# A mask laid under the scores by a matmul: contracting 128 rows, all but one zero, in place of one

## The chip, the cores and the metric

The kernel runs on all 8 cores of one Trainium2 chip. A core has five engines that run side by side: TensorE (PE, its weight loads listed apart as PEld), VectorE (DVE), ScalarE (ACT), GpSimd (POOL) and SyncE (SP), which here only issues DMAs. The metric is the device time of the slowest core in microseconds; lower is better.

## The reference

Two transformer pieces follow each other, on x of shape (2, 2048, 512) and a context of shape (2, 77, 512).

```python
# piece 1: decoder layer, 16 heads of 32
x = layernorm(x + attention(x, x, x, mask) @ o_w + o_b)
x = layernorm(x + attention(x, ctx, ctx, None) @ co_w + co_b)
x = layernorm(x + relu(x @ lin1_w + lin1_b) @ lin2_w + lin2_b)
# piece 2: cross attention, 16 heads of 64
q = (x @ Wq + bq);  k = (ctx @ Wk + bk);  v = (ctx @ Wv + bv)
scores = q k^T / sqrt(64)
scores = where(context_mask == 0, -inf, scores)      # context_mask: (2, 77), ints
out = softmax(scores) v @ Wo + bo + x
out = layernorm(out)
```

The case is about piece 2, the last attention. Its context mask is the same for every query row and every head; it differs only along the 77 context positions.

## The kernel before

Each core has 512 query rows (SHARE) of one batch element, in T = 4 tiles of P = 128. Matrix products are made in three matmuls each (lines 117, 118, 119: high times low part, low times high, high times high), so operands exist as a hi and a lo tile. Each engine's instructions are written out by hand, one program per engine; they meet through semaphores. Nothing reorders them.

In the last part of the program (one Block) TensorE runs `join` (output product of the first attention), `cross` (first cross attention), `feed` (feed-forward), and `second` (the last attention). `Cross` is the class of both cross attentions; only `second` is masked.

A cross attention works in 16 blocks n = 4t + g, of tile t and four heads. `cross_order` lays the steps of a block behind one another with lags: the scores of block n, the transposes ("turn") of block n - 4, in the first eight steps a query product of the second half of the rows, then, for whole tiles, the products with the values ("weigh"), the output product ("out") and the layer norm. So in steps 0 to 8 queries stand ahead of the scores, in steps 9 to 11 transposes and value products, in 12 to 15 output products.

The scores of a block are 6 matmuls of 154 columns, in two groups of three, into one PSUM bank of 4 x 77 = 308 columns. In `second` a mask matmul stands ahead of them and opens the bank: `one_row` (1 row, 128 ones) is the stationary operand, `mask_row` (1 row, 4 x 77 values, 0 or -2^126) the moving one, so every query row gets the mask added (line 1239). Behind the scores VectorE takes the maximum (L1358) and negates it (L1361), ScalarE takes the exponentials (L1325), VectorE inverts the sums (L1352), GpSimd multiplies (L1402), TensorE transposes (L1255), ScalarE (L1334, even blocks and all from 8 on) or VectorE (L1372, odd blocks up to 7) copies the transposed weights out of PSUM. The transposes use two banks in turn, so transposes n need the copy of n - 2. Value products are L1274.

VectorE makes `mask_row` in `vector_mask` (L1203, four operations, one for each head's 77 columns) at about 236 us, ahead of the splits of the weights for the feed-forward (`ring.rest`, L176). GpSimd writes the constants of `second` in `gpsimd_zero`, amid the splits of the hidden activations (L1489). The third layer norm (`tail3`) is VectorE's next work behind the last of those splits: L1025 adds the product to the residual, L1027, L1029 and L1031 follow, GpSimd makes the reciprocal deviation (L1043, L1046), L1038 ends it, TensorE transposes the tile (L1054).

Of the kernel before, what the change touches and what calls it, by code (L numbers as in the profile page):

```python
# [18 lines left out]
F32 = mybir.dt.float32  # L19
F32R = mybir.dt.float32r  # L20
BF16 = mybir.dt.bfloat16
I32 = mybir.dt.int32
ALU = mybir.AluOpType
# [4 lines left out]
P = 128  # L28
# [13 lines left out]
CTX = 77  # L42
# [3 lines left out]
BIG = 2.0 ** 126  # L46
# [25 lines left out]
class Banks:  # L72
# [5 lines left out]
    def __init__(self, psum, ready, read):  # L78
        self.psum, self.ready, self.read = psum, ready, read
        self.at, self.fills, self.turn = {}, [0] * 8, 0  # L80
# [1028 lines left out]
class Cross:  # L1109


    def __init__(self, k, setup, name, heads, hd, context, before, tail, q_units, o_units, q_kb, at, kd_kb, sc_kb,
                 pt_kb, small_kb, mask_kb=None, amid=None, filler=None):
        self.k, self.setup, self.name, self.hd, self.context = k, setup, name, hd, context
        self.before, self.tail, self.q_units, self.o_units, self.masked = before, tail, q_units, o_units, mask_kb is not None
        self.ng, self.hg = heads * hd // P, P // hd
        self.gb = self.ng // 4


        self.filler = filler  # L1120
        self.order = lambda ahead=0: cross_order(self.gb, amid, ahead)
        self.scale = float(hd) ** -0.5
        self.q = k.halves_at(f"{name}_q", q_kb, [P, self.ng, SHARE])
        self.att = at
        self.kd = k.halves_at(f"{name}_kd", kd_kb, [P, self.ng, self.hg * CTX])
        self.sc = [k.at(f"{name}_weights{s}", sc_kb + 4.9375 * s, [P, heads, CTX]) for s in range(2)]
        self.pt = [k.at(f"{name}_weights_t{s}", pt_kb + 8 * s, [CTX, heads, P]) for s in range(2)]
        self.top, self.neg, self.sums, self.inverse = (
            k.at(f"{name}_{n}", small_kb + i / 4, [P, T * heads])
            for i, n in enumerate(("max", "neg_max", "sums", "inverse")))  # L1130
        self.zeroed, self.kd_hi, self.kd_split = (k.sem(f"{name}_kd_{n}") for n in ("zeroed", "hi", "split"))
        self.q_hi, self.maxed, self.negated, self.inverted, self.weighted, self.att_hi = (
            k.sem(f"{name}_{n}") for n in ("q_hi", "maxed", "negated", "inverted", "weighted", "att_hi"))
        if self.masked:
            self.one_row = k.at("one_row", mask_kb, [1, P], F32R)
            self.mask_i = k.at("context_mask", mask_kb + 0.5, [1, CTX], I32)
            self.mask_row = k.at("mask_row", mask_kb + 0.8125, [1, 4, CTX], F32R)
            self.mask_in, self.mask_made = k.sem("context_mask_in"), k.sem("mask_row_made")

    def plan(self):  # L1140
# [29 lines left out]
    def gpsimd_zero(self, pool):  # L1170
        for h in self.kd:
            pool.memset(h[:, :, :].bitcast(F32), 0.0).then_inc(self.zeroed, 1)
        if self.masked:
            pool.memset(self.one_row[:, :].bitcast(F32), 1.0).then_inc(self.zeroed, 1)

    def blocks(self, h):

# [21 lines left out]

    def vector_mask(self, dve):  # L1200
        dve.wait_ge(self.mask_in, 16)
        for h in range(4):
            dve.tensor_scalar(self.mask_row[:, h, :], self.mask_i[:, :], 0.0, -BIG, ALU.is_equal,  # L1203
                              ALU.mult).then_inc(self.mask_made, 1)

    def query(self, pe, o, half):
# [21 lines left out]
    def tensor(self, pe):  # L1228
        k, banks, name = self.k, self.k.banks, self.name
        pe.wait_ge(self.kd_split, self.hg)  # L1230
        if self.masked:
            pe.wait_ge(self.mask_made, 4)
            pe.wait_ge(self.zeroed, 3)
        for what, n in self.order():
            if what == "score":
                t, g = divmod(n, 4)
                out = banks.claim(pe, f"{name}_s{n}")
                if self.masked:
                    pe.matmul(out[:, 0:4 * CTX], self.one_row[:, :],  # L1239
                              self.mask_row[:, :, :].rearrange("p h n -> p (h n)"), start=True, stop=False)  # L1240
                for m in range(self.gb):
                    o = g * self.gb + m
                    if t % 2 == 0:
                        q = f"{name}_q{o}_{t // 2}"
                        pe.wait_ge(banks.read_of(q), banks.drained(q))
                    cols = slice(m * self.hg * CTX, (m + 1) * self.hg * CTX)
                    last = product(pe, out[:, cols], [h[:, o, t * P:(t + 1) * P] for h in self.q],
                                   [h[:, o, :] for h in self.kd], not self.masked, m == self.gb - 1)
                last.then_inc(banks.ready, 1)
            elif what == "turn":  # L1250
                t, g = divmod(n, 4)
                out = banks.claim(pe, f"{name}_p{n}")
                pe.wait_ge(self.weighted, n + 1)
                for h in range(4):
                    last = pe.transpose(out[0:CTX, h * P:(h + 1) * P], self.sc[t % 2][:, g * 4 + h, :],  # L1255
                                        self.setup.ident[:, :])
                last.then_inc(banks.ready, 1)
            elif what == "query":
                self.query(pe, n, 1)
            elif what == "key":  # L1260
                self.filler.tensor_k(pe, (n,))
            elif what == "weigh":
                t, b = n
                if t == 0:
                    for u in range(len(self.context.v_units)):
                        v = f"{self.context.name}_v{u}"
                        pe.wait_ge(banks.read_of(v), banks.drained(v))
                for g in range(4):
                    pe.wait_ge(banks.read_of(f"{name}_p{4 * t + g}"), banks.drained(f"{name}_p{4 * t + g}"))
                out = banks.claim(pe, f"{name}_o{t}{b}")  # L1270
                for o in range(4):
                    for h in range(self.hg):
                        head = (b * 4 + o) * self.hg + h
                        last = pe.matmul(out[h * self.hd:(h + 1) * self.hd, o * P:(o + 1) * P],  # L1274
                                         self.context.v[:, head * self.hd:(head + 1) * self.hd],
                                         self.pt[t % 2][:, head, :], start=True, stop=True)
                last.then_inc(banks.ready, 1)
            elif what == "flip" and self.filler:
                if n[0] == T - 2:
                    self.filler.tensor_v(pe)  # L1280
                if n[0] < T - 1:
                    self.tail.turn(pe, n[0])
            elif what == "out":
                t, piece = n
                out = banks.claim(pe, self.tail.y(t)) if piece == 0 else banks.bank(self.tail.y(t))
                b, end = piece // 2, 2 * self.gb - 1
                pe.wait_ge(banks.read_of(f"{name}_o{t}{b}"), banks.drained(f"{name}_o{t}{b}"))
                w = k.ring.of(self.o_units[b])
                for c in range(piece % 2 * 2, piece % 2 * 2 + 2):
                    if t == 0:  # L1290
                        k.ring.wait_split(pe, self.o_units[b], c)
                    last = product(pe, out, [h[:, b * KC + c, t * P:(t + 1) * P] for h in self.att],
                                   [h[:, c, :] for h in w], piece == 0 and c == 0, piece == end and c == KC - 1)
                if piece == end:
                    last.then_inc(banks.ready, 1)
# [197 lines left out]
def build(nc, a, out):  # L1493
    with ExitStack() as ctx:
        k = Core(nc, ctx, a, out)
# [7 lines left out]
            for n, w in (("stats", 6), ("mean_var", 2), ("var_eps", 1), ("rstd", 1)))  # L1503
# [31 lines left out]
        second = Cross(k, setup, "second", H1, HD1, c1, tail3, tail4, ["q1_0", "q1_1"], ["o1_0", "o1_1"], 62,  # L1535
                       k.halves_at("second_att", 94, [P, 8, SHARE]), 132, 142, 0, 126, 43,
                       amid={o: (("query", o),) for o in range(8)})
# [149 lines left out]
        with nc.Block() as block:  # L1687
# [68 lines left out]
            def _(dve):  # L1756
# [11 lines left out]
                tail2.vector_turned(dve, T - 2)  # L1768
                tail2.vector_turned(dve, T - 1)
                c1.vector_v(dve)  # L1770
                second.vector_mask(dve)
                for name in ("lin1_2", "lin1_3", "lin2_0", "lin2_1", "lin2_2", "lin2_3", "q1_0"):
                    ring.rest(dve, name)
                tail3.vector_all(dve)
                for o in range(second.ng):
                    second.vector_q(dve, o, 0)
# [122 lines left out]
```

## Time and profile before

| | |
|---|---|
| runs, us | 420.66, 420.71, 453.5; median 420.71 |
| span of the profiled execution, slowest core (core 2) | 416.7 us |
| what lies between that span and the median of the runs | 4.0 us |
| spans of the 8 cores | 412.2 to 416.7 us |
| TensorE busy | 355.2 us (85%) |
| TensorE weight loads | 282.7 us (68%) |
| VectorE, ScalarE, GpSimd busy | 235.9, 199.5, 157.4 us |

The profiled execution's own time is given by its span alone. Engines overlap, so the busy times do not add up to the span. A matmul's listed duration reaches over the start of the next; the distance between two starts tells what it keeps TensorE from.

### The profile page before, as it was taken

The page shows a single profiled execution, that of the slowest core. Times are in us where ns is not written, and L with a number is a line of the kernel's source. Part 1 is how long each engine was busy: PE and PEld are TensorE (multiplying, and loading weights), DVE is VectorE, ACT ScalarE, POOL GpSimd, SP SyncE. Part 2 cuts the span into 40 slices and gives each one's busy share as a digit, 9 for nine tenths or more (in the row PEclk, how much of TensorE's full clock was granted, in tenths as well). Part 3 has the DMA queues.
Part 4 walks back from the last instruction along what each step waited for, and adds up shares of the span by engine and source line. Part 5 has one row for each costly group of instructions (what it writes and reads, how often), then busy time and mean ns, then how long its engine had stood idle before and what let it go on. Part 6 is the DMA issues. An engine that isn't in the chain of part 4 may idle for free.

```text
span 416.7 us, 6608 instructions; the slowest of 8 cores (412.2 to 416.7 us)
## 1 busy us (share of the span) xinstructions
PE 355.2 (85%) x2334; PEld 282.7 (68%) x2334; DVE 235.9 (57%) x524; ACT 199.5 (48%) x603; POOL 157.4 (38%) x173
## 2 busy tenths in 40 slices
PE   0769974799998287997989999999997799999993
PEld 0656853667665256996764988888886698877872
DVE  2585333789996068459667565262228734574455
ACT  3653302689996111577830476752221436565510
POOL 1002220015364354348623499750002643573212
PEclk9996996699999599999989999999999999999998
DMA  7996999533050110093300252222222020000001
GB/s 207 321 344 208 212 228 232 196 104 76 2 204 2 43 41 1 2 326 127 130 2 30 102 179 101 101 103 105 96 102 101 1 102 2 0 2 1 28 27 50
DMA packets 9097, 44.14 MB, mean 106 GB/s; under 512 B 1352, under 2 KB 1480, under 8 KB 4962
## 3 DMA queue, kind: packets, MB, share of 16 engines
q1 hardware_dynamic: 8770, 42.08, 32.6%
q0 software_dynamic: 288, 1.57, 1.2%
q8 instruction: 21, 0.34, 0.4%
q14 instruction: 18, 0.15, 0.1%
HBM read 37.09 MB, written 1.05 MB: 92 GB/s over the span
## 4 chain that ended last, share of the span: by engine, by line
PE 50%; DVE 9%; POOL 3%; issue 2%; ACT 1%; POOLq 0%; DVEq 0%; ACTq 0%
PE psum L117 14%; PE psum L118 13%; PE psum L119 13%; PE psum L1255 3%; PE psum L1274 2%; POOL var_eps L1043 2%; DVE stats L1027 2%; PE psum L611 2%; PE psum L623 2%; DVE stream L1025 2%; DVE stream L1038 1%; POOL rstd L1046 1%; PE psum L1239 1%; PE psum L1054 1%; DVE x_t_lo L1066 1%
## 5 line engine op out<-in xcount | busy, mean ns | idle before, releaser
L176 DVE TENSOR_TENSOR weights_lo<-weights_raw,weights_hi 128x512 fp32r<-128x512 f32 x36 | 33.4, 988 | 47.1 <-ACT weights_hi L168 47.1
L176 POOL TENSOR_TENSOR weights_lo<-weights_raw,weights_hi 128x512 fp32r<-128x512 f32 x36 | 46.0, 1291 | 32.4 <-ACT weights_hi L168 19.0
L117 PE MATMUL psum<-x_t_hi,weights_lo 128*128 128x256 f32 (+1 forms) x176 | 56.3, 320 | 0.0
L118 PE MATMUL psum<-x_t_lo,weights_hi 128*128 128x256 f32 (+1 forms) x176 | 55.1, 313 | 0.0
L119 PE MATMUL psum<-x_t_hi,weights_hi 128*128 128x256 f32 (+1 forms) x176 | 54.9, 312 | 0.0
L168 ACT ACTIVATE weights_hi<-weights_raw 128x512 fp32r<-128x512 f32 x56 | 31.2, 621 | 46.8 <-PE psum L119 28.3
L735 ACT ACTIVATE weights<-weights,scaled_min 128x384 f32<-128x384 f32 x64 | 38.8, 607 | 20.4 <-DVE scaled_min L728 19.7
L1043 POOL TENSOR_SCALAR var_eps<-mean_var 128x1 f32<-128x1 f32 x16 | 12.7, 793 | 87.3 <-DVE mean_var L1029 87.3
L728 DVE CUSTOM_DVE_ANT_0 weights<-psum,mask_bias 128x384 f32<-128x384 f32 x64 | 33.7, 546 | 10.4 <-PE psum L686 10.4
L692 PE MATMUL psum<-ident,weights 128*128 128x128 f32 x192 | 34.7, 292 | 2.7 <-ACT weights L735 2.7
L686 PE MATMUL psum<-k_stack,q_stack 96*128 96x384 f32 x64 | 30.0, 478 | 7.9 <-issue 7.3
L117 PEld LDWEIGHTS psum<-x_t_hi,weights_lo 128*128 128x128 f32 x176 | 33.1, 188 | 2.5
L118 PEld LDWEIGHTS psum<-x_t_lo,weights_hi 128*128 128x128 f32 x176 | 33.3, 189 | 2.0
L119 PEld LDWEIGHTS psum<-x_t_hi,weights_hi 128*128 128x128 f32 x176 | 33.0, 187 | 2.2
L692 PEld LDWEIGHTS psum<-ident,weights 128*128 128x128 f32 x192 | 26.6, 150 | 5.7 <-issue 3.9
L1060 ACT ACTIVATE x_t_hi<-psum 128x512 fp32r<-128x512 f32 x12 | 7.2, 597 | 46.8 <-PE psum L1054 46.8
L794 DVE COPY weights_t<-psum 128x384 f32<-128x384 f32 x48 | 26.5, 553 | 3.5 <-PE psum L692 3.4
L1325 ACT ACTIVATE second_weights<-psum,second_neg_max 128x77 f32<-128x77 f32 x64 | 19.9, 324 | 17.5 <-DVE second_neg_max L1361 17.5
L686 PEld LDWEIGHTS psum<-k_stack,q_stack 96*128 96x128 f32 x64 | 13.6, 215 | 17.9 <-issue 15.1
L117 PE MATMUL psum<-weights_hi,hidden_lo 128*128 128x512 f32 x64 | 25.5, 399 | 0.0
L119 PE MATMUL psum<-weights_hi,hidden_hi 128*128 128x512 f32 x64 | 25.4, 396 | 0.0
L118 PE MATMUL psum<-weights_lo,hidden_hi 128*128 128x512 f32 x64 | 25.4, 396 | 0.0
(168 smaller groups left out, 869.3 us busy)
## 6 DMA issues: line engine op xcount, KB each, us to landing
weights_raw<-in_weights SPq DMA_DIRECT2D x20, 1024.0 KB, 5.9
mask<-in_mask_blocks SPq DMA_DIRECT2D x4, 1024.0 KB, 16.0
q_stack<-query_chunks_hi SPq DMA_DIRECT2D x8, 256.0 KB, 10.5
v_raw<-in_weights SPq DMA_DIRECT2D x2, 1024.0 KB, 11.4
k_stack<-key_chunks_hi SPq DMA_DIRECT2D x8, 192.0 KB, 8.9
own_x_t<-in_x_t SPq DMA_DIRECT2D x1, 1024.0 KB, 6.7
ck_raw<-in_weights SPq DMA_DIRECT2D x1, 1024.0 KB, 22.1
cv_raw<-in_weights SPq DMA_DIRECT2D x1, 1024.0 KB, 24.9
```

The costliest lines, as they stand in the source:

```text
L117: pe.matmul(out, w[1], x[0], start=first, stop=False)
L118: pe.matmul(out, w[0], x[1], start=False, stop=False)
L119: return pe.matmul(out, w[0], x[0], start=False, stop=last)
L168: eng.activation(hi, src, ACT.Copy).then_inc(self.hi_done[s % 2], 1)
L176: eng.tensor_tensor(self.halves[s % 2][1][:, c, :], self.raw[u % 2][:, c, :], self.halves[s % 2][0][:, c, :].bitcast(F32), ALU.subtract).t ...
L686: pe.matmul(out[:, 0:WIN], proj.q[j][0:3 * HD0, o, qt * P:(qt + 1) * P], proj.keys[j][0:3 * HD0, o, :], start=True, stop=True).then_inc(ba ...
L692: last = pe.transpose(out[:, c * P:(c + 1) * P], self.weights[:, n % SLOTS, c * P:(c + 1) * P], ident[:, :])
L728: dve.tensor_tensor_reduce(self.weights[:, n % SLOTS, :], banks.bank(f"s{n}")[:, 0:WIN], self.proj.bias[:, qt, :], -self.SCALE, 3.0e38, AL ...
L735: act.activation(self.weights[:, n % SLOTS, :], self.weights[:, n % SLOTS, :], ACT.Exp, bias=self.low[:, n:n + 1], scale=-1.0, accum_out=s ...
L794: dve.tensor_copy(self.moved_to(n), src).then_inc(banks.read_of(f"t{n}"), 1)
L1043: pool.tensor_scalar(self.var_eps[t][:, :], self.mean_var[t][:, 1:2], EPS, None, ALU.add).then_inc(self.eps_added, 1)
L1325: last = act.activation(self.sc[t % 2][:, g * 4 + h, :], banks.bank(f"{name}_s{n}")[:, h * CTX:(h + 1) * CTX], ACT.Exp, bias=self.neg[:, c ...
```

## The change

`one_row` becomes a 128 x 128 tile of ones and `mask_row` 128 rows high. GpSimd sets all of `mask_row` to zero first (one memset more), VectorE writes the mask into its row 0 only. The mask matmul then contracts 128 rows, 127 of which add zero. Since VectorE now must come after GpSimd's memset, `vector_mask` moves behind the splits.

```diff
@@ Cross.__init__ @@
-            self.one_row = k.at("one_row", mask_kb, [1, P], F32R)
+            self.one_row = k.at("one_row", mask_kb, [P, P], F32R)
             self.mask_i = k.at("context_mask", mask_kb + 0.5, [1, CTX], I32)
-            self.mask_row = k.at("mask_row", mask_kb + 0.8125, [1, 4, CTX], F32R)
+            self.mask_row = k.at("mask_row", mask_kb + 0.8125, [P, 4, CTX], F32R)
@@ gpsimd_zero @@
             pool.memset(self.one_row[:, :].bitcast(F32), 1.0).then_inc(self.zeroed, 1)
+            pool.memset(self.mask_row[:, :, :].bitcast(F32), 0.0).then_inc(self.zeroed, 1)
@@ vector_mask @@
         dve.wait_ge(self.mask_in, 16)
+        dve.wait_ge(self.zeroed, 4)
         for h in range(4):
-            dve.tensor_scalar(self.mask_row[:, h, :], self.mask_i[:, :], 0.0, -BIG, ALU.is_equal,
+            dve.tensor_scalar(self.mask_row[0:1, h, :], self.mask_i[:, :], 0.0, -BIG, ALU.is_equal,
                               ALU.mult).then_inc(self.mask_made, 1)
@@ tensor @@
             pe.wait_ge(self.mask_made, 4)
-            pe.wait_ge(self.zeroed, 3)
+            pe.wait_ge(self.zeroed, 4)
@@ block.vector @@
                 c1.vector_v(dve)
-                second.vector_mask(dve)
                 for name in ("lin1_2", "lin1_3", "lin2_0", "lin2_1", "lin2_2", "lin2_3", "q1_0"):
                     ring.rest(dve, name)
+                second.vector_mask(dve)
                 tail3.vector_all(dve)
```

On VectorE, between the values of the context (L645) and the third layer norm (L1025), before:

```order
L645 TENSOR_TENSOR c_values<-psum,c_v_row 77x512 x2
L1203 TENSOR_SCALAR mask_row<-context_mask 1x77 x4
L176 TENSOR_TENSOR weights_lo_52<-weights_raw_49,weights_hi_51 128x512 x4
L176 TENSOR_TENSOR weights_lo_54<-weights_raw_50,weights_hi_53 128x512 x4
...
L176 TENSOR_TENSOR weights_lo_52<-weights_raw_49,weights_hi_51 128x512 x4
L1025 TENSOR_TENSOR stream<-psum,stream 128x512
L1027 BN_STATS stats_55<-stream 128x6
```

and with the change:

```order
L645 TENSOR_TENSOR c_values<-psum,c_v_row 77x512 x2
L176 TENSOR_TENSOR weights_lo_52<-weights_raw_49,weights_hi_51 128x512 x4
L176 TENSOR_TENSOR weights_lo_54<-weights_raw_50,weights_hi_53 128x512 x4
...
L176 TENSOR_TENSOR weights_lo_52<-weights_raw_49,weights_hi_51 128x512 x4
L1205 TENSOR_SCALAR mask_row<-context_mask 1x77 x4
L1025 TENSOR_TENSOR stream<-psum,stream 128x512
L1027 BN_STATS stats_55<-stream 128x6
```

The four mask operations now stand behind all seven units of splits and directly ahead of the third layer norm's first operation.

On GpSimd, amid the splits of the hidden activations, with the change (before, the row of L1175 is missing, and `one_row` is 1x128):

```order
L1491 TENSOR_TENSOR hidden_lo<-hidden_raw,hidden_hi 128x512 x2
L1172 MEMSET second_kd_hi 128x1232
L1172 MEMSET second_kd_lo 128x1232
L1174 MEMSET one_row 128x128
L1175 MEMSET mask_row 128x308
L1491 TENSOR_TENSOR hidden_lo<-hidden_raw,hidden_hi 128x512 x6
```

One memset is added, ahead of six splits. TensorE's order is unchanged.

## Rows read from the trace of the kernel before

**Rows 1.** The page, its first line.

```profile
span 416.7 us, 6608 instructions; the slowest of 8 cores (412.2 to 416.7 us)
```

**Rows 2.** Stretch of blocks 5-7: us; busy PE, PEld, DVE, ACT, POOL; clock; DMA.

```profile
353.60:362.70 9.10, 9.10 (x70) 8.22 (x69) 4.89 (x16) 6.06 (x31) 4.46 (x5) 1.00 0.00 0
```

**Rows 3.** Timeline, TensorE, block 0: start us, duration us, instruction.

```profile
339.87 0.28 PE L119 MATMUL psum<-x_t_hi,weights_hi 128*128 128x256 f32 x1
340.08 0.41 PE L1239 MATMUL psum<-mask_row,one_row 1*128 1x308 f32 x1
340.42 0.34 PE L117 MATMUL psum<-second_kd_hi,second_q_lo 128*128 128x154 f32 x1
340.59 0.28 PE L118 MATMUL psum<-second_kd_lo,second_q_hi 128*128 128x154 f32 x1
340.70 0.27 PE L119 MATMUL psum<-second_kd_hi,second_q_hi 128*128 128x154 f32 x1
```

**Rows 4.** Timeline, TensorE's weight loads, block 0.

```profile
340.08 0.18 PEld L1239 LDWEIGHTS psum<-mask_row,one_row 1*128 1x128 f32 x1
340.41 0.19 PEld L117 LDWEIGHTS psum<-second_kd_hi,second_q_lo 128*128 128x128 f32 x1 [0.15 <-issue]
```

**Rows 5.** Timeline, TensorE, first cross attention, query to scores.

```profile
181.47 0.28 PE L119 MATMUL psum<-x_t_hi,weights_hi 128*128 128x256 f32 x1
181.59 0.31 PE L117 MATMUL psum<-cross_kd_hi,cross_q_lo 128*128 128x308 f32 x1
181.73 0.30 PE L118 MATMUL psum<-cross_kd_lo,cross_q_hi 128*128 128x308 f32 x1
```

**Rows 6.** Timeline, TensorE, first cross attention, scores behind transposes.

```profile
188.90 0.60 PE L1255 MATMUL psum<-ident,cross_weights 128*77 128x128 f32 x4
189.25 0.39 PE L117 MATMUL psum<-cross_kd_hi,cross_q_lo 128*128 128x308 f32 x1
189.48 0.30 PE L118 MATMUL psum<-cross_kd_lo,cross_q_hi 128*128 128x308 f32 x1
```

**Rows 7.** Timeline, TensorE, blocks 8 to 11 (brackets: idle before).

```profile
363.77 0.60 PE L1255 MATMUL psum<-ident,second_weights 128*77 128x128 f32 x4
364.30 0.40 PE L1239 MATMUL psum<-mask_row,one_row 1*128 1x308 f32 x1
365.37 0.66 PE L1255 MATMUL psum<-ident,second_weights 128*77 128x128 f32 x4
370.01 0.66 PE L1255 MATMUL psum<-ident,second_weights 128*77 128x128 f32 x4 [0.20 <-DVE second_weights_t L1372]
```

**Rows 8.** Timeline, VectorE, the copies of transposes 3 and 5.

```profile
364.65 0.66 DVE L1372 COPY second_weights_t<-psum 77x512 f32<-77x512 f32 x1
369.31 0.65 DVE L1372 COPY second_weights_t<-psum 77x512 f32<-77x512 f32 x1
```

**Rows 9.** Timeline, VectorE, mask operations; start of third layer norm.

```profile
236.17 1.38 DVE L1203 TENSOR_SCALAR mask_row<-context_mask 1x77 fp32r<-1x77 int32 x2
236.28 2.52 DVE L1203 TENSOR_SCALAR mask_row<-context_mask 1x77 fp32r<-1x77 int32 x2
...
310.44 2.50 DVE L176 TENSOR_TENSOR weights_lo<-weights_raw,weights_hi 128x512 fp32r<-128x512 f32 x4 [8.75 <-ACT weights_hi L168]
312.86 0.69 DVE L1025 TENSOR_TENSOR stream<-psum,stream 128x512 f32<-128x512 f32 x1
```

**Rows 10.** Timeline, TensorE, end of tile 0's product; transposes.

```profile
312.09 0.39 PE L119 MATMUL psum<-weights_hi,hidden_hi 128*128 128x512 f32 x1
...
317.01 0.63 PE L1054 MATMUL psum<-ident,stream 128*128 128x128 f32 x4 [1.71 <-DVE stream L1038]
```

**Rows 11.** GpSimd: memset among the groups by line; then two timeline rows.

```profile
L1172 POOL MEMSET second_kd_lo<- 128x1232 f32 x1 | 1.1, 1132 | 0.0
...
263.38 1.28 POOL L1489 TENSOR_TENSOR hidden_lo<-hidden_raw,hidden_hi 128x512 fp32r<-128x512 f32 x1 [0.89 <-ACT hidden_raw L1480]
...
314.57 0.78 POOL L1043 TENSOR_SCALAR var_eps<-mean_var 128x1 f32<-128x1 f32 x1 [35.89 <-DVE mean_var L1029]
```

## The prediction

> **What bounds the kernel now.** I read the page first: the span is 416.7 us [rows 1]. Then the busy time by stretch: in the second attention TensorE is busy for all of the 9.10 us that three blocks take, at a granted clock of 1.00, VectorE for 4.89 and ScalarE for 6.06 [rows 2]. Then TensorE's instructions in order of time. The sixteen mask matmuls, one per block of four heads, are all there, and from 340 to 395 us TensorE stands still only twice, once ahead of transposes 7, for 0.20 us [rows 7], and once right behind; so whatever TensorE does less in this stretch ends the kernel earlier, unless another engine takes over. (A matmul's distance to the next start is what it really occupies, since the ends overlap.)
>
> In the queries 128x256 matmuls start 0.12 us apart, the 128x154 scores 0.11 us (340.59 to 340.70). Around the mask this breaks: 0.21 us from the last query matmul to the mask matmul, 0.34 from it to the first score, 0.17 to the second [rows 3]. Together 0.72 us. The weight load tells why: ordinary loads start together with the matmul ahead of their own; the load that follows the mask's starts at 340.41, after 0.15 us of idle, practically with its matmul (340.42) [rows 3, 4]. Nothing is overlapped where the used part of the array changes from 128 rows to one and back. The same pattern stands in the blocks of odd tiles, where TensorE waits for no query ahead of its scores, so I don't put it down to a wait.
>
> **The change, part by part.** (1) The mask matmul contracts 128 rows over 308 columns. The trace has exactly this shape, between exactly these neighbours, in the first cross attention: 181.47, 181.59, 181.73, that is 0.12 us after the query matmul, and 0.14 until the next [rows 5]. A full-height mask should stand 0.12 behind the query, give way after 0.14, and the first score after 0.11: 0.37 us where 0.72 are spent, a gain of 0.35 us. That holds for nine blocks (0 to 8), behind queries, and for the four (12 to 15) behind output products, where the three distances look alike: 13 by 0.35 = 4.55 us. Blocks 9 and 11 come behind transposes. The mask now starts 0.53 us after the four transposes began (363.77 to 364.30) [rows 7], and then the 0.34 and 0.17 follow: 1.04. In the cross attention a 128x308 matmul starts 0.35 after the four transposes began and takes 0.23 in first place [rows 6]: 0.35 + 0.23 + 0.11 = 0.69, gain 0.35 each, 0.70 in all. For block 10, behind the products with the values (64 columns wide, so the first pitch behind them is taken as 0.23 too), I count only what lies behind its start: 0.34 + 0.17 now, 0.23 + 0.11 then, so 0.17. TensorE's work shrinks by 4.55 + 0.70 + 0.17 = 5.4 us.
>
> Bounds: nothing, if rows do not matter; and if the mask matmul cost nothing at all beyond its neighbours' usual 0.12 + 0.11, then 16 by 0.49 = 7.8 us. I take 5.4, since the row of the same shape is the nearest there is.
>
> The Trainium skill has rules on both sides. In "TensorE: Matmul & The Clock Gate", section "Why this matters for your kernels", a single matmul of K=32 takes the same time as K=128, and its section "LDWEIGHTS (loading the stationary operand)" makes the load depend on columns alone. By them this part is worth 0 and the time 0.44 us longer, a result that stands among the rivals. The trace agrees with the second (0.18 against 0.19 us) [rows 4]; on the first it shows 0.34 against 0.14 us at the same 308 columns [rows 3, 5].
>
> (2) What of it is given back. Blocks 9 to 11 run without queries between them, and VectorE is then late. Transposes 5 (at 365.37) need the bank whose copy VectorE ends at 364.65 + 0.66 = 365.31 [rows 7, 8]; that copy stands behind the reduction of block 8 and does not move when block 9's mask gets shorter. So block 9 gives 0.06 instead of 0.35. Transposes 7 (370.01) already wait 0.20 us for the copy of 369.31 [rows 7, 8], which stands behind the reduction of block 10, so block 11 gives nothing, its 0.35 becomes wait: that wait grows to about 0.55. Lost: 0.29 + 0.35 = 0.64. In the other blocks the copy of the bank lies further ahead of the transposes than the shortening goes. TensorE's net is 5.4 - 0.64 = 4.8 us.
>
> (3) VectorE's four mask operations move from 236 us, where VectorE had nothing due, to the end of the last split ahead of the third layer norm. There they are in the way: the split starts at 310.44 and lasts 2.50, and the sum of tile 0 starts at 312.86, with no idle, although TensorE's last matmul for it started at 312.09 and lasts 0.39, ending 312.48 [rows 9, 10]. TensorE then waits 1.71 us for this chain (317.01) [rows 10] and again at every later tile, so the delay goes through whole. Its size: the first two operations start 0.11 us apart, later ones take 2.52/2 = 1.26 us [rows 9]. The slow ones ran beside GpSimd's elementwise work; at 312.9 GpSimd has stood idle for tens of microseconds (35.89 us before 314.57) [rows 11]. So I take 4 by 0.11 = 0.44 us; bounds 0.44 and 0.11 + 3 by 1.26 = 3.9 us. Below 0.44 a reason is missing, since VectorE is already the late one.
>
> (4) GpSimd's added memset. A 128x1232 one takes 1.13 us, so 308 columns cost at most that, and by their share 0.3 us [rows 11]. Making the row of ones 128 partitions high is put at nothing, as the width stays. Behind them stand the splits of the hidden activations, and these have caught up with their source by 263.38, ahead of which GpSimd idles 0.89 us [rows 11]. TensorE reads them only in the second half of the feed-forward. If this cover were gone, it would cost the 0.3 us. The zero wait raised from 3 to 4 on TensorE and the new one on VectorE are met long before they are asked for.
>
> Sum: -4.8 + 0.44 = -4.4 us: the span goes from 416.7 to 412.3. The median of the runs, 420.71, is 4.0 us above the profiled span, and I leave those 4.0 as they are: 416.3 us. That is 1%, half of the 2% that a measurement of this kernel can about tell from no change.
>
> **Rivals.** *Rows do not matter.* The 0.35 belong to the mask matmul's place: it opens the bank, and two groups of products accumulate on it. For it: the weight loads of one row and of 128 take 0.18 and 0.19 us, so neither seems to care for rows [rows 4]; against it: the load that loses its overlap on both sides, and 128x308 matmuls that open banks at 0.14 us. TensorE gains 0, the mask operations cost 0.44: 421.2 us.
>
> *The softmax chain eats more.* In blocks 9 to 12 VectorE, ScalarE and GpSimd have little room, and from block 4 on the step shrinks from 3.03 (9.10/3) to 2.68 us. If half of the 4.8 goes, 420.7 - 2.4 + 0.4 = 418.7. Against it: a third and more of the time is free on each of them [rows 2].
>
> *The mask operations at their slow price, in front of the layer norm: the slower side.* If 1.26 us belongs to the operation (one partition, integers in) and not to GpSimd beside it, the third layer norm starts 3.9 us later. For it: three of four took it; against it: the first did not, and GpSimd is idle now. It decides for slower from the point where TensorE gives back less than 3.9/16 = 0.24 us per mask matmul. With only the exit gained, 16 by 0.17 = 2.7, the time is 421.9; with my full 4.8 it is 419.8.
>
> *More than forecast*, towards the 7.8 of the bound: 413.3.
>
> **How the numbers follow.** Forecast 0.70; softmax chain 0.10; rows do not matter 0.12; slow mask operations 0.05, of which 0.03 at 419.8 and 0.02 slower than before; more 0.03. Predicted time 416.3. Its own uncertainty is about a microsecond either way (distances read to 0.01 us, sixteen times, and the 4.0 around the span). Range 415.2 to 420.0: it takes in the forecast, the softmax rival and 419.8, 0.83 in all. Faster by over 2% means under 412.3: 0.02. Slower by over 2%, above 429.1, no case reaches: 0.01. Within 2%: 0.97.
>
> **What would show it.** The mask matmul about 0.30 us long instead of 0.40, 0.12 behind its query matmul and 0.14 ahead of the next, its weight load no longer at its own start. Steps of blocks 4 to 8 of 2.68 us instead of 3.03. The wait of transposes 7 near 0.55 us. The four mask operations inside about half a microsecond at 312.9, and the sum of tile 0 that much later. What would make it wrong: distances around the mask that stay as they are, mask operations of over a microsecond, or new waits of TensorE in blocks 4 to 8 or 12 to 15.

## The result and the profile after

| | before | changed |
|---|---|---|
| median of the runs, us | 420.38 (6 runs) | 416.12 (6 runs) |
| lowest, us | 418.02 | 415.64 |
| ratio, 95% interval | 1 | 0.9918 (0.9894 to 0.9943) |
| profiled span, slowest core, us | 416.7 | 414.1 |

The kernel became faster by 0.8%: 3.4 us by the ratio, 4.3 by the medians. The forecast was 416.3 us. A second measurement beside other kernels gave 0.991 (0.9876 to 0.9943). (The ratio leaves out disturbed runs, such as the one of 453.5 us; the medians do not.) The profiled span came out at 414.1 us, 1.8 above the 412.3 that the prediction adds up to; why the median met the forecast all the same stands in the point-by-point part.

The page of the changed kernel (core 3, its slowest), its first line and the granted clock in 40 slices of the span (10.4 us each; a digit is the clock in tenths of full speed, and 9 stands for 90% or more):

```profile
span 414.1 us, 6610 instructions; the slowest of 8 cores (410.2 to 414.1 us)
PEclk9985996689999889999989999999998999999998
```

Around the mask of block 0, TensorE in order of time (start us, duration us, instruction), which answers to [rows 3]:

```profile
342.00 0.28 PE L119 MATMUL psum<-x_t_hi,weights_hi 128*128 128x256 f32 x1
342.11 0.31 PE L1241 MATMUL psum<-mask_row,one_row 128*128 128x308 f32 x1
342.26 0.24 PE L117 MATMUL psum<-second_kd_hi,second_q_lo 128*128 128x154 f32 x1
342.33 0.27 PE L118 MATMUL psum<-second_kd_lo,second_q_hi 128*128 128x154 f32 x1
342.44 0.27 PE L119 MATMUL psum<-second_kd_hi,second_q_hi 128*128 128x154 f32 x1
```

and its weight loads, which answer to [rows 4]:

```profile
342.00 0.19 PEld L1241 LDWEIGHTS psum<-mask_row,one_row 128*128 128x128 f32 x1
342.12 0.19 PEld L117 LDWEIGHTS psum<-second_kd_hi,second_q_lo 128*128 128x128 f32 x1
```

From the last query matmul the mask matmul now stands 0.11 us away instead of 0.21, gives way after 0.15 instead of 0.34, and the first score after 0.07 instead of 0.17: 0.33 us where 0.72 were spent. The mask's weight load starts at 342.00, together with the query matmul ahead of its own; the first score's weight load starts at 342.12, beside the mask matmul (342.11) and ahead of its own (342.26). The overlap is there again. The matmul is also 0.31 us long instead of 0.41, at the same 308 columns.

In blocks 8 to 11, which answer to [rows 7]:

```profile
362.40 0.60 PE L1257 MATMUL psum<-ident,second_weights 128*77 128x128 f32 x4
362.75 0.39 PE L1241 MATMUL psum<-mask_row,one_row 128*128 128x308 f32 x1
...
364.18 0.66 PE L1257 MATMUL psum<-ident,second_weights 128*77 128x128 f32 x4 [0.41 <-DVE second_weights_t L1374]
...
368.84 0.66 PE L1257 MATMUL psum<-ident,second_weights 128*77 128x128 f32 x4 [0.80 <-DVE second_weights_t L1374]
369.87 1.09 PE L1276 MATMUL psum<-second_weights_t,c_values 77*64 77x128 f32 x16 [0.36 <-DVE second_att_lo L1384]
```

The mask stands 0.35 us behind the start of the four transposes, where it was 0.53. But ahead of transposes 5 TensorE now waits 0.41 us, and ahead of transposes 7 0.80 instead of 0.20, both for VectorE's copies. The wait ahead of the value products, the last row, is as long as before:

```profile
371.04 1.09 PE L1274 MATMUL psum<-second_weights_t,c_values 77*64 77x128 f32 x16 [0.36 <-DVE second_att_lo L1382]
```

The copy for transposes 5 did not keep its place behind block 8. VectorE's negation of block 8's maxima stands ahead of it. Before (core 2), with GpSimd's multiplication done before it begins:

```profile
363.35 0.69 POOL L1402 TENSOR_TENSOR second_weights<-second_weights,second_inverse 128x308 f32<-128x308 f32 x1
364.48 0.17 DVE L1361 TENSOR_SCALAR second_neg_max<-second_max 128x4 f32<-128x4 f32 x1
```

and changed (core 3):

```profile
362.74 0.70 POOL L1404 TENSOR_TENSOR second_weights<-second_weights,second_inverse 128x308 f32<-128x308 f32 x1
363.11 0.36 DVE L1363 TENSOR_SCALAR second_neg_max<-second_max 128x4 f32<-128x4 f32 x1
```

With the shorter blocks the negation begins while GpSimd still multiplies, and it ends at 363.47, just behind GpSimd at 363.44: 0.36 us in place of 0.17. At block 10 it takes 0.75 instead of 0.54, and again ends with GpSimd's instruction (368.13 and 368.10). Counted from the transposes ahead of them (4 and 6), both copies come 0.2 us later for it.

Ahead of the third layer norm, VectorE, which answers to [rows 9]:

```profile
311.32 2.50 DVE L176 TENSOR_TENSOR weights_lo<-weights_raw,weights_hi 128x512 fp32r<-128x512 f32 x4 [8.75 <-ACT weights_hi L168]
313.74 0.51 DVE L1205 TENSOR_SCALAR mask_row<-context_mask 1x77 fp32r<-1x77 int32 x4
314.18 0.67 DVE L1025 TENSOR_TENSOR stream<-psum,stream 128x512 f32<-128x512 f32 x1
```

The split starts at 311.32; the sum of tile 0 2.86 us later, where it was 2.42. The four mask operations take the 0.44 between. TensorE on the same core (core 3), which answers to [rows 10]:

```profile
318.31 1.04 PE L1054 MATMUL psum<-ident,stream 128*128 128x128 f32 x4 [2.14 <-DVE stream L1038]
319.01 0.77 PE L117 MATMUL psum<-weights_hi,hidden_lo 128*128 128x512 f32 x1
319.58 0.63 PE L118 MATMUL psum<-weights_lo,hidden_hi 128*128 128x512 f32 x1
320.01 0.63 PE L119 MATMUL psum<-weights_hi,hidden_hi 128*128 128x512 f32 x1
```

It waits 2.14 us instead of 1.71. And the four transposes take 1.04 us instead of 0.63, the 128x512 matmuls behind them start 0.43 us apart, not 0.23. The stretch behind, as busy time by stretch (us; PE, PEld, DVE, ACT, POOL; clock; DMA), shows a granted clock of 0.50, that is 1.2 GHz of 2.4:

```profile
320.00:321.00 1.00, 1.00 (x4) 0.79 (x3) 0.50 (x1) 0.00 (x0) 0.92 (x2) 0.50 0.00 0
```

Core 2 of the same execution had the same wait, and kept its clock:

```profile
315.77 0.63 PE L1054 MATMUL psum<-ident,stream 128*128 128x128 f32 x4 [2.14 <-DVE stream L1038]
316.15 0.48 PE L117 MATMUL psum<-weights_hi,hidden_lo 128*128 128x512 f32 x1
```

**A finer measure than the runs.** The spans of the cores differ by up to 6 us in one profiled execution (410.9 to 416.8 us in run 6 below), and all of that arises before VectorE's last split ahead of the third layer norm starts; from there to the end all cores agree within 0.1 or 0.2 us, unless the clock falls. So I set the kernels side by side by that stretch (from the start of that split to the end), read from the eight cores of each profile. The last column counts the cores where the clock fell, at the third layer norm (N) or in the second attention (A).

```
kernel           split->sum  sum->mask 0  mask 0->15  ->end   whole, clock kept   clock fell
before              2.42        27.2         43.8      32.9        106.3            none of 8
changed             2.85        27.15        39.3      32.6        101.9            102.8: 5 N
```

Sum to mask 0 becomes 27.9 where the clock fell. The change is worth 106.3 - 101.9 = 4.4 us on the three cores that kept their clock and 3.5 on the other five. The stretch says nothing of what lies before it.

### The profile page after: what moved, and what is told of

It reads as the page before. It is cut to its first block, busy times and chain, and to the rows that moved or that the text cites. A ratio compares the mean times of both kernels' runs of the same rounds, so it can differ in the third digit from the quotient of the medians.

```text
span 414.1 us, 6610 instructions; the slowest of 8 cores (410.2 to 414.1 us)
## 1 busy us (share of the span) xinstructions
PE 353.0 (85%) x2334; PEld 285.2 (69%) x2334; DVE 232.9 (56%) x524; ACT 199.6 (48%) x603; POOL 157.8 (38%) x174
## 4 chain that ended last, share of the span: by engine, by line
PE 50%; DVE 9%; POOL 3%; issue 2%; ACT 1%; POOLq 0%; DVEq 0%; ACTq 0%
PE psum L117 14%; PE psum L119 13%; PE psum L118 13%; PE psum L1257 3%; PE psum L1276 2%; POOL var_eps L1043 2%; PE psum L611 2%; PE psum L623 2%; DVE stream L1038 2%; DVE stats L1027 2%; DVE stream L1025 1%; POOL rstd L1046 1%; PE psum L1054 1%; ACT cross_weights L1327 1%; PE psum L1241 1%
## 5 line engine op out<-in xcount | busy, mean ns | idle before, releaser
L176 DVE TENSOR_TENSOR weights_lo<-weights_raw,weights_hi 128x512 fp32r<-128x512 f32 x36 | 32.3, 959 | 52.6 <-ACT weights_hi L168 52.6
```

The costliest lines, as they stand in the source:

```text
L176: eng.tensor_tensor(self.halves[s % 2][1][:, c, :], self.raw[u % 2][:, c, :], self.halves[s % 2][0][:, c, :].bitcast(F32), ALU.subtract).t ...
```

## The experiments

Twelve kernels, in three groups of four; the kernels of a group shared the runs of before. Edits are to the changed kernel, unless another is named.

**1. The changed kernel again.** No edit.

> The changed kernel once more, beside the three others, as their measure: ratio to before 0.992 (0.989 to 0.994). By the theory TensorE's wait ahead of the third layer norm's first transposes is 2.14 us on every core, and on several cores, not all, the granted clock is at half for about 3 us behind it.

Measured: 0.991 (0.9876 to 0.9943). The wait is 2.14 us on all eight cores, as expected; but here the clock fell behind it on all eight, where several were expected: whole stretch 102.7 us.

**2. Mask operations earlier.**

```diff
-                for name in (..., "lin2_3", "q1_0"):
+                for name in (..., "lin2_3"):
                     ring.rest(dve, name)
                 second.vector_mask(dve)
+                ring.rest(dve, "q1_0")
```

> The mask stays 128 rows high, but VectorE makes it ahead of the split of q1_0 instead of behind it, where it idles 8.7 us. Theory: the wait ahead of the first transposes returns from 2.14 to 1.71 us, the clock stays at full on all eight cores, and the kernel gains 0.44 us everywhere and 0.75 more on the cores whose clock fell: 1.0 to 1.2 us under the changed kernel, ratio to before 0.989. Rival (the clock falls by chance, whatever the wait): 0.44 us, and some cores still show the half clock in that place.

Measured: 0.9906 (0.9875 to 0.9938). The runs alone do not tell it from run 1. The stretch does: 101.5 us against 102.7, which is 1.2 us, where 1.0 to 1.2 were expected. On core 0, the mask operations (durations min/median/max, first and last start) and the first transposes:

```profile
L1205 DVE TENSOR_SCALAR mask_row<-context_mask x4: 180/182/185, 301.8 to 302.2; 1x77 fp32r<-1x77 int32 x4
317.23 0.63 PE L1054 MATMUL psum<-ident,stream 128*128 128x128 f32 x4 [1.71 <-DVE stream L1038]
```

The wait is 1.71 us again and the transposes take 0.63. No core lost its clock at the layer norm. One did in the second attention, and came to 103.0 us.

**3. Only the move: the old one-row mask, made late.** Before, with `second.vector_mask(dve)` behind all the splits.

> The old one-row mask, with only the move of VectorE's four mask operations to the place behind the last split. Theory: slower than before by 0.44 us of wait, and by 0.75 us more where the clock falls, in all 0.4 to 1.2 us, ratio 1.001 to 1.003, with the distances 0.21, 0.34, 0.17 around the mask matmul as before. Rival (the move costs nothing that matters): ratio 1.000.

Measured: 1.0017 (0.9992 to 1.0043), which includes 1, so the runs alone do not show a loss. The stretch does: 106.7 us on two cores, 107.5 on the six whose clock fell, against 106.3: +0.4 and +1.2, as the theory had it.

**4. The one-row mask closes the bank.** Before, with the mask matmul taken from its place ahead of the scores (not shown in the diff) and put behind them; the first score opens the bank.

```diff
+                    last = product(..., m == 0, m == self.gb - 1 and not self.masked)
+                if self.masked:
+                    last = pe.matmul(out[:, 0:4 * CTX], self.one_row[:, :],
+                                     self.mask_row[...], start=False, stop=True)
```

> The old one-row mask, made where it was, but its matmul stands behind the six score matmuls and closes the bank, instead of opening it. Theory (the change from 128 rows to one and back costs): the distances around it stay near 0.2 us ahead and 0.34 and 0.17 behind, the time stays that of before, ratio 0.998 to 1.002. Rival (the place costs: it opens the bank and two groups accumulate on it): mask matmul 0.14 us from its neighbours, 4 to 5 us gained, ratio 0.990.

Measured: 0.9977 (0.9947 to 1.0008); stretch 105.8 us on all cores. TensorE in order of time, at one block:

```profile
353.96 0.28 PE L118 MATMUL psum<-second_kd_lo,second_q_hi 128*128 128x154 f32 x1
354.07 0.27 PE L119 MATMUL psum<-second_kd_hi,second_q_hi 128*128 128x154 f32 x1
354.27 0.40 PE L1247 MATMUL psum<-mask_row,one_row 1*128 1x308 f32 x1
354.60 0.66 PE L1255 MATMUL psum<-ident,second_weights 128*77 128x128 f32 x4
```

The scores are 0.11 us apart, the mask stands 0.20 behind the last of them, and the next instruction 0.33 behind the mask. The penalty moved along with the one row. Of 4.4 us the new place gave 0.5. The rival that the opening of the bank costs falls.

**5 and 6. Masks 32 and 64 rows high.** Run 2 with `one_row` and `mask_row` of 32 and of 64 rows.

> Early mask operations, one_row and mask_row 32 rows high. Theory (any height that the 128-row matmuls around it do not share breaks the overlap): mask matmul 0.40 us long and distances 0.21, 0.34, 0.17 as with one row, time near before (ratio 0.998 to 1.002). Rival (only one row is slow, say because of a single partition's reads): distances of the 128-row mask, ratio 0.989.

> The same with 64 rows. Theory: as 32 rows, distances 0.21, 0.34, 0.17 and ratio near 1.000, unless the penalty shrinks with height; rival (price falls with height): something between, ratio about 0.995.

Measured: 1.0021 (1.0003 to 1.0038) and 1.0003 (0.9976 to 1.0029), stretches 106.3 and 106.4 us. 64 rows, TensorE:

```profile
353.40 0.28 PE L119 MATMUL psum<-x_t_hi,weights_hi 128*128 128x256 f32 x1
353.61 0.40 PE L1241 MATMUL psum<-mask_row,one_row 64*128 64x308 f32 x1
353.94 0.34 PE L117 MATMUL psum<-second_kd_hi,second_q_lo 128*128 128x154 f32 x1
354.12 0.28 PE L118 MATMUL psum<-second_kd_lo,second_q_hi 128*128 128x154 f32 x1
```

0.21, 0.33, 0.18: the distances of one row. With 32 rows they are 0.21, 0.34 and 0.18. Up to 64 rows the price does not shrink with height. The ratio of 32 rows lies just above 1, with a stretch that is that of before; what the runs differ by there was not followed up.

**7. 96 rows.** The same with 96.

> The same with 96 rows. Here the theory is open: the 96-row matmuls of the first attention and the 77-row ones of the value products stand beside 128-row ones. If the array is used in halves and quarters of its height, 96 rows take the whole of it, and the distances are those of 128 rows, 0.12, 0.14, 0.07, ratio 0.989. If any height other than 128 breaks the overlap, distances as with one row and ratio 1.000.

Measured: 0.9917 (0.9889 to 0.9945), stretch 101.6 us (seven cores; one lost its clock in the second attention, 103.1).

```profile
353.74 0.28 PE L119 MATMUL psum<-x_t_hi,weights_hi 128*128 128x256 f32 x1
353.85 0.31 PE L1241 MATMUL psum<-mask_row,one_row 96*128 96x308 f32 x1
354.00 0.24 PE L117 MATMUL psum<-second_kd_hi,second_q_lo 128*128 128x154 f32 x1
354.07 0.28 PE L118 MATMUL psum<-second_kd_lo,second_q_hi 128*128 128x154 f32 x1
```

0.11, 0.15, 0.07: the distances of 128 rows. So it is not a difference in rows as such; between 64 and 96 the mask matmul joins its neighbours. The Trainium skill, "TensorEngine Tiling (Array Packing)", section "Tiling Modes", lists tiles that are 32, 64 or 128 rows high and says: "Changing tiling mode (not just tile) drains the TensorE". The runs agree in where the price begins: 1, 32 and 64 rows pay about 0.39 us each time, 96 and 128 do not. That what is paid is a drain, no run here shows by itself.

**8. No mask matmul.** Run 2 without it; the scores are not masked.

> The sixteen mask matmuls are left out (so the scores are not masked), the mask operations stay, early. It prices the mask matmul as a whole. Theory: per block 0.14 us less than full_early at most, since 0.33 us from query to second score becomes 0.23; in blocks 9 to 11 nothing, as VectorE's copies end the waits there: 13 by 0.10 to 0.14, so 1.3 to 1.8 us under full_early, ratio 0.985. Rival (TensorE's saving is swallowed by the softmax chain in all blocks): as full_early, 0.989.

Measured: 0.9878 (0.9839 to 0.9917); stretch 100.0 us on five cores, 101.6 on three whose clock fell in the second attention. So, as the theory had it, the full-height mask matmuls cost 1.5 us in all, and the one-row ones 106.3 - 100.0 = 6.3. Who waited for whom in the second attention, core 0 (us in total, times, longest; core 2, which kept its clock, shows the same):

```profile
PE psum L1254 <- DVE second_weights_t L1371: 1.9, 2, 1.1
PE psum L1273 <- DVE second_att_lo L1381: 0.4, 1, 0.4
```

The waits for the copies grow from 1.2 us (0.41 + 0.80) to 1.9: part of a shorter TensorE is again taken by VectorE.

**9. Mask operations twice.** VectorE makes the mask twice in the late place.

> The changed kernel, but VectorE makes the mask twice in the late place (eight operations instead of four). Theory (the wait of TensorE ahead of the third layer norm brings the clock down): wait 2.14 + 0.44 to 0.6 = 2.6 to 2.7 us, clock at half behind it on all or nearly all cores, 0.5 to 1.2 us over the changed kernel, ratio to before 0.994. Rival (the clock is chance): some cores as before, 0.5 us over.

Measured: 0.9925 (0.9906 to 0.9944). The first transposes on core 0:

```profile
317.16 1.08 PE L1054 MATMUL psum<-ident,stream 128*128 128x128 f32 x4 [2.69 <-DVE stream L1038]
```

The wait is 2.69 us as expected, but the clock fell on six of eight cores, no more than at 2.14. Stretch 102.5 us (two cores) and 103.1 (six): 0.6 us over the changed kernel where the clock was kept, 0.3 where it fell, as the fall costs less here, 0.6 us. So a longer wait did not bring more falls, and this run does not decide between the theory and its rival.

**10. ScalarE takes the copies.** `n >= LAST_MOVES` becomes `n >= (3 if self.masked else LAST_MOVES)` in `scalar` and `vector`.

> The changed kernel, with the copies of transposes 3, 5 and 7 of the last attention moved from VectorE to ScalarE. Theory (VectorE's copies end the two waits of 0.41 and 0.80 us at transposes 5 and 7): both waits go or nearly go; the wait ahead of the value products (0.36) may stay, since it hangs on VectorE too, or shrink. Gain 0.8 to 1.5 us on the changed kernel, ratio to before 0.989. Rival (ScalarE or GpSimd is as late, or the wait moves to the value products): gain under 0.3 us.

Measured: 0.9923 (0.99 to 0.9946), which the runs do not tell from the changed kernel; stretch 101.2 us (clock kept, two cores) against 101.9 for the changed kernel, 102.1 where the clock fell at the layer norm, 103.7 on one core where it fell twice. All waits of TensorE in the second attention, core 1:

```profile
PE psum L1276 <- DVE second_att_lo L1384: 1.4, 1, 1.4
```

Both waits for copies are gone and the one ahead of the value products grew from 0.36 to 1.4 us. The sum fell by only 0.2, though the distance from mask 0 to 15 fell by 0.6. Neither side had the size: the gain in the stretch is 0.7 us, not 0.8 to 1.5 and not under 0.3.

**11. Both.** Runs 2 and 10 together.

> Early mask operations and the copies by ScalarE together. If both gains hold apart from each other: 1.2 + 1.2 = 2.4 us under the changed kernel, ratio to before 0.986.

Measured: 0.9898 (0.9878 to 0.9918), median 414.21 us, the lowest of its group. Clock kept: 100.8 us (four cores). On the other four the clock fell in the second attention, behind the long wait: 102.4 us. Core 0, the value products and the stretch behind (busy times, clock 0.59):

```profile
362.83 1.09 PE L1276 MATMUL psum<-second_weights_t,c_values 77*64 77x128 f32 x16 [1.35 <-DVE second_att_lo L1384]
364.00:367.00 3.00, 3.00 (x11) 2.53 (x12) 0.37 (x1) 1.78 (x8) 2.02 (x3) 0.59 0.01 3
```

So where the clock was kept this is 1.1 us less than the changed kernel (101.9 to 100.8), and where it fell 0.4 less (102.8 to 102.4), since this fall costs 1.6. The 2.4 us that were expected did not come: at best it is 2.0 (102.8 to 100.8), and behind the longer wait the clock fell on half of the cores. The interval overlaps that of the changed kernel: the runs do not show that this version beats it.

**12. ScalarE's copies in both attentions.** `LAST_MOVES = 3`.

> The same, and in the first cross attention too the copies of the odd transposes from 3 on go to ScalarE, where TensorE waits 1.9 us for VectorE's copies before. If these waits go: another 1 to 1.9 us, ratio 0.982. Rival: ScalarE splits weights there and is late in turn, no gain.

Measured: 0.9911 (0.989 to 0.9932), stretch 100.9 us on one core, 102.4 on seven. The first cross attention lies ahead of that stretch. There the 1.9 us of waits for copies went, but TensorE then waits 1.0 us for VectorE ahead of the value products, and stands idle 1.4 us with nothing in the profile that it waited for. From the first score to the last value product it takes 47.1 us instead of 47.4 on the cores that kept their clock there: 0.3 us gained, where 1 to 1.9 were expected, and nothing that the runs show. The rival (no gain) was nearer, but for another reason: the waits are for VectorE, not for ScalarE.

## Why the prediction was right, point by point

- **Mask matmul as a 128x308 one** (0.35 us per block): right in kind and short in size, 0.39, since the first score gives way after 0.07 and not 0.11; the steps of blocks 4 to 7 came to 2.63 us, not 2.68. Behind output products the first distance is 0.33 us before and 0.23 after, not like the one behind queries, but it falls by the same 0.10. Blocks 9 and 11 also gave 0.39 in TensorE's own work (0.35 + 0.23 + 0.07 = 0.65 of 1.04), block 10 0.2. That makes 13 by 0.39 + 0.78 + 0.2 = 6.0 instead of 5.4 us. The whole of the 1-row penalty was the change of height (runs 4 to 7).
- **Given back to VectorE's copies** (0.64 us): mis-sized, at about 1.2. TensorE's idle times there went from 0.20 + 0.36 to 0.41 + 0.80 + 0.36, which is 1.0 more. By starts, from transposes 4 to 5 it is 1.78 us where 1.60 less the 0.39 were due, so 0.57 lost, and ahead of transposes 7 0.60 more. The prediction had 0.29 and 0.35: it let both copies keep their distance from the blocks ahead of them, and they came 0.2 us later, behind negations that now ended with GpSimd's instruction. That GpSimd holds them up is read from the rows (on core 2 before and core 3 changed, every negation of the second attention that takes 0.20 us or more ends 0.02 to 0.03 us behind an instruction of GpSimd); it was not tried by a run. Run 10 shows that the copies ended these waits.
- Net of the two, 4.8 forecast and 4.8 measured: 4.4 between masks 0 and 15 (43.77 - 39.34), 0.3 behind, 0.1 ahead of mask 0. The two misses cancelled, which is luck.
- **Four mask operations in front of the layer norm** (0.44 us): right, 2.42 to 2.85 on every core; the first and the last start 0.4 us apart, 181 ns each (run 2 shows the same operations with nobody waiting for them).
- **"The delay goes through whole"**: this step missed. It went through whole and brought the clock down behind it. TensorE stood idle 2.14 us instead of 1.71, and on 5 of 8 cores (8 of 8 in run 1) the transposes and some 3 us of matmuls ran at 1.2 GHz, for 0.8 us more. Run 3 shows it without the high mask, run 2 shows it gone. The forecast of 4.4 us is met on the cores that kept their clock (4.4) and is 0.9 too high on the others (3.5), and the kernel's time is that of the slowest core.
- **"I leave those 4.0 as they are"**: that 416.12 lies so near to 416.3 is luck in part. In all 164 executions on record with both numbers, the time is 1.8 us (1.75 to 1.86) above the span of the slowest core. The other 2.2 us of the 4.0 were the difference between one execution of before and the median of three. The changed kernel's median lies 2.0 above its profiled span, not 4.0. In run 1's group, where before ran 34 times, its median is 418.9 us; from there the same 4.4 us lead to 414.5, and the changed kernel's median there is 415.5: 1.0 above, close to the 0.9 of the missed step.
- **GpSimd's memset** (0.3 us, hidden): 0.35 us, and TensorE waits for nothing between 225 us and the layer norm, as before. The row of ones takes 0.19 us at either height.
- The rival that rows do not matter fell on the first distance; what it leaned on, equal weight loads (0.18, 0.19 us), is true and decides nothing. The rival of slow mask operations fell too: beside an idle GpSimd none took over 0.19 us. The rival of the softmax chain holds in blocks 9 to 11 only.

## What to carry to other kernels

A small matmul amid full-height ones should be as high as they are, filled up with zeros (96 rows did as well here, 64 did not): its price is not its columns but the change of height, 0.39 us each time. Look for it by the distance between starts and by a weight load that starts together with its own matmul. And place side work where no wait of TensorE hangs on it, since a longer wait can cost its clock too; run 2, with the same work 11 us earlier, gives 1.2 us back. And when one engine's work is shortened, the others' instructions fall beside each other anew: a copy that was on time can come late.

## What the runs showed of the hardware

- The penalty steps: 1, 32 and 64 rows 0.72 us from the query to the second score, 96 and 128 rows 0.33.
- Granted clock behind a wait of TensorE ahead of the third layer norm: none of 72 cores fell behind 1.71 us (nine profiles), 25 of 32 behind 2.14 us (four profiles), 6 of 8 behind 2.69 us. A fall costs 0.6 to 0.9 us there and 1.5 to 1.6 in the second attention, where it struck none of 40 cores behind waits of 0.20 and 0.36 us (before and runs 3 to 6). It struck behind waits of 0.41 and 0.80 us close together on 2 of 40 cores (one each in runs 2 and 7, none in the changed kernel and runs 1 and 9), behind one of 1.4 us on 12 of 24 (1, 4 and 7 of 8 in runs 10, 11 and 12), and on 3 of 8 in run 8. Which cores it strikes is open.
- The spread of the cores' spans arises in the first 311 us. One part shows in the traces: at 207 to 213 us, in the first cross attention, the clock falls on 47 of the 112 cores (3 of 8 before, 4 of 8 changed), and from the first score to the last value product it then takes 49.0 us instead of 47.4 (run 12 is 0.3 shorter on both, and one core of run 4, whose clock fell twice, takes 50.4). What sets the rest was not tried.
- VectorE's mask operations, 1x77, beside an idle GpSimd: 0.18 us each, 0.11 us apart. Before, beside GpSimd's splits, three of the four took 1.3 us, and each of the three ended 0.05 to 0.06 us behind one of GpSimd's instructions; the negations of the second attention show the same.
